# Expert stage of a fused two-layer kernel: turns by VectorE in 32x32 blocks, bounced through memory, in place of TensorE's transposes

### What does this kernel compute?

```python
xf = layernorm(x).reshape(T, D)                # T = 8192 tokens, D = 128
shared = silu(xf @ Ws_up) @ Ws_down
aff = xf @ centroids.T                         # E = 64
_, idx = top_k(aff + expert_biases, 8)
w = sigmoid(take_along_axis(aff, idx, axis=1))
w = w / (sum(w, axis=-1, keepdims=True) + 1e-08)
cw = zeros((T, E)).at[arange(T)[:, None], idx].add(w)
h = silu(einsum('td,edf->etf', xf, W_up))
routed = einsum('etd,te->td', einsum('etf,efd->etd', h, W_down), cw)
x = x + shared + routed
```

### What does the change do?

Three turns are taken out of TensorE's queue. Rows and sums: VectorE transposes in 32x32 blocks, SyncE stores the result to memory in pieces of 512 bytes a row, so placed that one load of the whole brings the blocks to their places. Gates: VectorE transposes in blocks, and two stores put the blocks where they belong in `gates_scratch`. ScalarE's copies out of PSUM go, with one copy from the loaded tile left. GpSimd marks the chosen experts (the difference to the array with the chosen replaced by -3.0e38, then the smaller of this and 1) instead of VectorE's not_equal. The constant 1e-8 is a 65th column of the array that is summed, instead of an instruction of its own. In step 2 the last down product stands before the up products. The norm of chunk c + 2 comes in step 1 instead of 12, and in the first chunk the routing runs three steps later. Chunk 0 keeps TensorE's transposes.

```diff
+    def turn_rows(self, dve, c):
+        at_least(dve, self.norms.normed, c + 1)
+        self.nc.vector.transpose(self.x_turned.rearrange("p (b j i) -> p b j i", b=4, j=4),
+                                 self.norms.xn.rearrange("p j (b i) -> p b j i", b=4)).then_inc(self.rows_turned, 1)
+
+    def store_rows(self, sp, c, blocks=range(4)):
+        at_least(sp, self.rows_turned, c)
+        at_least(sp, self.x_loaded, 16 * (c - 1))
+        for b in blocks:
+            place = self.x_scratch[32 * b:32 * b + 32].rearrange("i (a r) -> a i r", a=4)
+            sp.dma_start(place, self.x_turned[:, b * P:(b + 1) * P]).then_inc(self.x_stored, 16)
+
+    def load_rows(self, sp, c):
+        at_least(sp, self.x_stored, 64 * c)
+        at_least(sp, self.affine, c)
+        at_least(sp, self.turned_out, c)
+        at_least(sp, self.x_low, c)
+        sp.dma_start(self.xs.rearrange("p a r -> p (a r)"), self.x_scratch).then_inc(self.x_loaded, 16)
+
+    def store_sums(self, sp, yT, y_out, c, blocks):
+        at_least(sp, y_out, c + 1)
+        at_least(sp, self.y_loaded, 16 * c)
+        for a in blocks:
+            place = self.y_scratch[32 * a:32 * a + 32].rearrange("k (b r) -> b k r", b=4)
+            sp.dma_start(place, yT[:, a * P:(a + 1) * P]).then_inc(self.y_stored, 16)
+
+    def load_sums(self, sp, y_added, c):
+        at_least(sp, self.y_stored, 64 * (c + 1))
+        at_least(sp, y_added, c)
+        sp.dma_start(self.y_rows, self.y_scratch).then_inc(self.y_loaded, 16)
...
-    def compare(self, dve, c):
-        at_least(dve, self.marked, c + 1)
-        self.nc.vector.tensor_tensor(self.chosen, self.rep, self.biased, ALU.not_equal).then_inc(self.compared, 1)
+    def compare(self, pool, c):
+        wait_apart(pool, self.marked, c + 1, self.idle["pool"])
+        self.nc.gpsimd.tensor_tensor(self.chosen, self.biased, self.rep, ALU.subtract).then_inc(self.compared, 1)
+        wait_apart(pool, self.compared, 2 * c + 1, self.idle["pool"])
+        self.nc.gpsimd.tensor_scalar(self.chosen, self.chosen, 1.0, None, ALU.min).then_inc(self.compared, 1)
...
-        self.nc.vector.tensor_reduce(self.wsum, self.w_top, AX.X, ALU.add).then_inc(self.added_up, 1)
-
-    def add_eps(self, dve, c):
-        wait_apart(dve, self.added_up, 2 * c + 1, self.idle["dve"])
-        self.nc.vector.tensor_scalar(self.wsum_e, self.wsum, 1e-8, None, ALU.add).then_inc(self.added_up, 1)
+        self.nc.vector.tensor_reduce(self.wsum, self.w_row, AX.X, ALU.add).then_inc(self.added_up, 1)
...
+    def turn_gates_in_blocks(self, dve, c):
+        at_least(dve, self.gates, c + 1)
+        self.nc.vector.transpose(self.gT.rearrange("p (b a i) -> p b a i", b=2, a=4),
+                                 self.cw.rearrange("p a (b i) -> p b a i", b=2)).then_inc(self.g_out, 1)
...
     def store(self, sp, c, b):
-        wait_apart(sp, self.g_out, c + 1, self.idle["sp"])
-        sp.dma_start(self.scratch[b], self.cwF.rearrange("e j t -> e (j t)")).then_inc(self.stored, 16)
+        at_least(sp, self.g_out, c + 1)
+        for half in range(2):
+            place = self.scratch[b, 32 * half:32 * half + 32].rearrange("i (j r) -> j i r", j=4)
+            sp.dma_start(place, self.gT[:, half * P:(half + 1) * P]).then_inc(self.stored, 16)
...
# SyncE, step i of chunk c
+                    if i == 9 and c > 0:
+                        routing.load_sums(sp, y_added, c - 1)
+                    if i == 15 and exists(c + 2):
+                        routing.load_rows(sp, c + 2)
                     wait_apart(sp, gated, c * FULL + (i + 1 - SPREAD), idle["sp"])
                     routing.spread_gates(sp, (r // GROUPS) % 3, i)
+                    if i in (6, 7) and c > 0:
+                        routing.store_sums(sp, yT, y_out, c - 1, (2 * i - 12, 2 * i - 11))
+                    if 10 <= i < 14 and exists(c + 2):
+                        routing.store_rows(sp, c + 2, (i - 10,))
...
# VectorE
+                def y_turn(c):
+                    at_least(dve, down_done, (c + 1) * GROUPS)
+                    at_least(dve, routing.y_stored, 64 * c)
+                    nc.vector.transpose(yT.rearrange("p (a j i) -> p j a i", a=4, j=4),
+                                        py[:].rearrange("p (j a k) -> p j a k", j=4, a=4)).then_inc(y_out, 1)
...
+                    if live(n, 0, turns) and i == 2 and n >= GROUPS:
+                        y_turn(chunk(0) - 1)
...
-                        if i == 6:
-                            routing.compare(dve, c + 1)
+                        if i == 6 + late:
                             routing.invert(dve, c + 1, 0)
...
+                        if i == (FULL - 1 if first else 12):
+                            routing.turn_gates_in_blocks(dve, c + 1)
...
+                    if i == 5 and exists(c + 2):
+                        routing.turn_rows(dve, c + 2)
...
# ScalarE
-                        if i == 2 and not first:
-                            y_copy(c - 1)
...
-                    if i == (1 if first else 0):
-                        routing.turned_copy(act, pt, c + 1)
-                        routing.high_part(act, pt, (r // GROUPS + 1) % 3)
+                    if i == (3 if first else 0):
+                        routing.high_part(act, c + 1, (r // GROUPS + 1) % 3)
...
-                    if i == 13:
-                        routing.gates_copy(act, pt, c + 1)
...
# TensorE
-                        if not (isinstance(n, int) and n < UPS_AHEAD):
+                        if not (isinstance(n, int) and n < UPS_AHEAD) and i != 2:
                             up(n, i, r % 3, (r // GROUPS) % 3)
                     if live(n, RING, turns):
                         down(n - RING, (r - RING) % GROUPS, r % 3, chunk(RING))
+                    if live(n, 0, turns) and i == 2:
+                        up(n, i, r % 3, (r // GROUPS) % 3)
...
-                    if i == 0 and exists(c + 1):
-                        routing.turn_in(pe, pt, c + 1)
-                    if i == (3 if first else 1) and exists(c + 1):
+                    if i == (4 if first else 1) and exists(c + 1):
                         routing.affinities(pe, pt_aff, c + 1)
-                    if i == 4 and not first:
-                        at_least(pe, routing.aff_out, c + 2 if exists(c + 1) else c + 1)
-                        turn_out(c - 1)
-                    if i == 13 and exists(c + 1):
-                        wait_apart(pe, y_added, c, idle["pe"])
-                        routing.turn_gates(pe, pt, c + 1)
```

More of the change, by code:

```diff
@@ L252, in _ @@
                 sp.wait_ge(tables_landed, 16 * len(tables))
-                routing.store(sp, 0, 0)
+                routing.store_first(sp)
                 sp.wait_ge(routing.stored, 16)
@@ L445, in step @@
                         routing.low_part(pool, 0, 0)
+                    if isinstance(t, int) and t == looped + 12:
+                        routing.preset_eps(pool)
                     if isinstance(t, int) and t == looped + 13:
+                        routing.compare(pool, 0)
                         routing.weigh_all(pool, nc.gpsimd, "pool", 0)
@@ L784, in __init__ @@
         self.xs = carve([4, P])
+        self.y_rows = carve([4 * P])
         self.aff = carve([4, E])
@@ L794, in __init__ @@
         self.w_all = carve([4, E])
-        self.w_top = carve([4, E])
+        self.w_row = carve([4, E + 1])
+        self.w_top = self.w_row[:, :, 0:E]
         self.wsum = carve([4])
-        self.wsum_e = carve([4])
         self.wrec = carve([4])
         self.cw = carve([4, E])
-        self.cwF = carve([4, P])[0:E]
+        self.gT = self.gate.rearrange("p j e -> p (j e)")
+        self.cwF = self.y_rows[0:E]
         self.gt = [carve([2, 512]) for k in range(self.SPREAD)]
         assert taken[0] <= 2 * PAIRS * P
+        self.x_turned = norms.xc.rearrange("p j d -> p (j d)")
         self.scratch = nc.dram_tensor("gates_scratch", (3, E, 512), F32, kind="Internal").ap()
+        self.x_scratch = nc.dram_tensor("x_scratch", (P, 512), F32, kind="Internal").ap()
+        self.y_scratch = nc.dram_tensor("y_scratch", (P, 512), F32, kind="Internal").ap()
+        self.rows_turned = sem("r_rows_turned")
+        self.x_stored = sem("r_x_stored")
+        self.x_loaded = sem("r_x_loaded")
+        self.y_stored = sem("r_y_stored")
+        self.y_loaded = sem("r_y_loaded")
         self.turned = sem("r_turned")
@@ L818, in __init__ @@
         self.added_up = sem("r_added_up")
+        self.eps_preset = sem("r_eps_preset")
         self.normaliser = sem("r_normaliser")
@@ L846, in await_turned, with high_part @@
         wait_apart(eng, self.turned, c + 1, self.idle["pool"])
[L848 to L853, removed]
+    def high_part(self, act, c, b):
+        at_least(act, self.x_loaded, 16 * c)
+        self.nc.scalar.copy(self.xh[:, b, :].rearrange("p (j a k) -> p j a k", j=4, a=4),
+                            self.xs.rearrange("p a (j k) -> p j a k", j=4)).then_inc(self.turned_out, 1)
```

(91 more changed lines are left out.)

39 lines of the change are left out of this document (14 added, 25 removed).

### What did one profiled run look like?

How to read it: one execution, slowest core, us unless ns; L and a number is a source line. 1 busy time by engine, 2 the same in 40 slices (tenths; PEclk the granted TensorE clock), 3 DMA queues, 4 the chain that set the end, 5 groups by cost and what they waited for, 6 DMA issues and landing times. The chain is left out here.

```text
span 1231.6 us, 28610 instructions
## 1 busy us (share of the span) xinstructions
PE 1207.8 (98%) x9923; PEld 989.1 (80%) x9923; DVE 1071.3 (87%) x2075; ACT 919.5 (75%) x1598; POOL 746.1 (61%) x828
## 2 busy tenths in 40 slices
PE   8999999999999999999999999999999999999997
PEld 6787887777888888888888888888888878799976
DVE  7999998997798898987988988988879887889996
ACT  5899998887777777777777777777777776777762
POOL 5677777855476565654654755656646523477773
PEclk9999999999999999999999999999999999999999
DMA  6411111108867777677687677677776776111004
GB/s 155 102 36 30 34 30 32 37 14 196 187 172 176 178 182 175 168 182 176 167 193 177 172 184 176 179 175 174 182 176 165 188 187 177 39 31 31 23 2 137
DMA packets 126414, 160.05 MB, mean 130 GB/s; under 512 B 21016, under 2 KB 59744, under 8 KB 126304
## 3 DMA queue, kind: packets, MB, share of 16 engines
q1 hardware_dynamic: 121472, 156.36, 51.3%
q10 hardware_dynamic: 4832, 2.30, 0.7%
HBM read 152.31 MB, written 6.29 MB: 129 GB/s over the span
## 5 line engine op out<-in xcount | busy, mean ns | idle before, releaser
L1084 POOL TENSOR_TENSOR e_ml<-e_m,e_mh 128x1024 fp32r<-128x1024 f32 x80 | 191.9, 2406 | 146.6 <-ACT e_mh L1241 146.6
L1241 ACT CAST e_mh<-e_m 128x1024 fp32r<-128x1024 f32 x256 | 267.5, 1045 | 6.5 <-DVE e_m L1164 6.5
L1231 ACT ACTIVATE shared<-shared 128x1024 f32<-128x1024 f32 x171 | 173.0, 1012 | 132.2 <-PE shared L1269 130.9
L1173 DVE TENSOR_TENSOR e_ml<-e_m,e_mh 128x1024 fp32r<-128x1024 f32 x176 | 241.9, 1374 | 25.8 <-ACT e_mh L1241 25.8
L1164 DVE TENSOR_TENSOR e_m<-shared,raw 128x1024 f32<-128x1024 f32 x171 | 207.2, 1212 | 54.0 <-ACT shared L1231 54.0
L1284 PE MATMUL e_py<-e_mh,wdl 128*128 128x512 f32 x512 | 202.9, 396 | 0.0
L1283 PE MATMUL e_py<-e_mh,wdh 128*128 128x512 f32 x512 | 202.6, 396 | 0.0
L1287 PE MATMUL e_py<-e_ml,wdh 128*128 128x512 f32 x512 | 160.9, 395 | 0.1
L1267 PE MATMUL shared<-r_xh,wuh 128*128 128x512 f32 x349 | 141.4, 405 | 0.1
L1269 PE MATMUL shared<-r_xl,wuh 128*128 128x512 f32 x349 | 137.9, 395 | 0.0
L1268 PE MATMUL shared<-r_xh,wul 128*128 128x512 f32 x349 | 137.9, 395 | 0.0
(11 more groups left out here) (256 smaller groups left out, 2817.5 us busy)
## 6 DMA issues: line engine op xcount, KB each, us to landing
raw<-gates_scratch SPq DMA_DIRECT2D x512, 256.0 KB, 4.2
x_res<-in_x_dram SPq DMA_DIRECT2D x64, 64.0 KB, 1.8
xcT<-in_ctxT_dram SPq DMA_DIRECT2D x64, 64.0 KB, 1.9
held<-in_ctx_dram SPq DMA_DIRECT2D x32, 128.0 KB, 2.1
raw<-in_L_ffn_W_up_dram SPq DMA_DIRECT2D x4, 512.0 KB, 5.0
raw<-in_L_ffn_W_down_dram SPq DMA_DIRECT2D x4, 512.0 KB, 5.8
gates_scratch<-raw SPq DMA_DIRECT2D x16, 128.0 KB, 2.3
out_dram<-t_res SPq DMA_DIRECT2D x8, 256.0 KB, 2.9
```

The lines of the kernel that those rows point to most:

```text
L1084: nc.gpsimd.tensor_tensor(flat(ml[k][:]), flat(m[k][:]), flat(mh[k][:]).bitcast(F32), ALU.subtract).then_inc(m_low[1], 1)
L1173: nc.vector.tensor_tensor(flat(ml[k][:]), flat(m[k][:]), flat(mh[k][:]).bitcast(F32), ALU.subtract).then_inc(m_low[0], 1)
L1231: nc.scalar.activation(flat(pu[k]), flat(pu[k]), ACT.Silu).then_inc(silued, 1)
L1241: nc.scalar.copy(flat(mh[k][:]), flat(m[k][:])).then_inc(m_high, 1)
```

### What were the times without the change?

| | |
|---|---|
| median of 3 | 1233.09 us (1231.79 to 1233.2) |
| profiled execution | 1233.57 us, its span 1231.6 us |
| TensorE (PE) busy | 1207.8 us, 98% |
| VectorE (DVE) busy | 1071.3 us, 87% |
| ScalarE (ACT) busy | 919.5 us, 75% |
| GpSimd (POOL) busy | 746.1 us, 61% |
| SyncE's DMA queue | 121472 packets, 156.36 MB, 51.3% of 16 engines |
| gate loads | 512 of 256 KB, median 4.2 us from issue to landing |

### What was predicted before the run?

The prediction took TensorE, busy for all 200 us in the expert stage, as the limit. It summed 1233.1 - 19.8 (transposes removed) + 4 (losses) = 1217.3 us and predicted 1217 us, 8 times in 10 between 1211 and 1228.

### What happened to the run time?

Change in run time: +0.51%.

The changed kernel takes 1239.89 us (1235.76 to 1240.59, four runs) against 1233.08 us: a ratio of 1.0051, 95% interval 1.0028 to 1.0074. It is 6.8 us slower, where 16 us less were forecast. The profiled execution is the fastest of the four (1235.76 us, span 1234.0), 2.4 us of span above the one before.

A forecast was written before the change was run, and what follows sets the result against it.

The forecast's parts named there:

- TensorE is the limit, and every set of four transposes taken from its queue gives 0.44 us: Expert stage: TensorE busy all 200 us; removing one set starts the next product 0.35 us sooner, 0.44 us in all.
- The 19.8 us: TensorE in the expert stage: three sets of transposes removed in each of 15 chunks, 45 x 0.44 us, all on the path.
- GpSimd gains some 1.5 us of 48, which it has: GpSimd, per chunk: the change adds some 1.5 us of work in 48 us, and it has that time free.
- 3 us lost once, and 1 us elsewhere: First chunk: gates come later, at group 15, and the new ring fills late, 3 us once; another 1 us elsewhere.
- the sum: Whole kernel: 1233.1 - 19.8 + 4 = 1217.3 us, with TensorE's granted clock in the expert stage read as 1.00.
- stays near its old load: VectorE: gives up the comparison and a small addition, gains three block transposes (0.6, 0.6, 0.3 us); load about as before, 175.2 us.
- the comparison given up: VectorE's marking of the chosen experts: dropping it was counted as 2.06 us less work a chunk.
- The way to the other side that was named: Block transposes at twice the price and 512-byte pieces delaying gates' loads: 1.6 us or more a chunk, about 1238 us; slower 0.08.
- the ring: The gates' ring, loaded four groups (11 us) ahead: expected to hold although bounces add about 1 MB to 8 MB a chunk.

### Why was the prediction wrong?

The prediction said 1217 us (1211 to 1228) and faster with a chance of 0.89; the kernel takes 1239.89 us, 0.5% more than before. **The main cause is the schedule that came with the change. GpSimd now norms ahead of its routing and waits there for statistics that VectorE takes only then, which costs TensorE 0.86 us in each of twelve chunks. And the bounced rows and gates of chunk 1 come late, which stops TensorE for 9.2 us more than before in chunk 0 and drops its clock, 14 us in all. With the statistics taken earlier and chunk 1 turned by TensorE, and 43 of the 45 turns still taken off TensorE, the kernel took 1221.84 us, 12.0 us (1.0%) less than the kernel before, which ran beside it at 1233.88 us.**

- *TensorE is the limit, and every set of four transposes taken from its queue gives 0.44 us: right.* With the statistics taken earlier, seven chunks take 46.85 us against 48.25 before, 1.40 less where 3 x 0.44 = 1.32 was forecast. The 19.8 us were there.
- *"GpSimd gains some 1.5 us of 48, which it has": the step that failed.* It priced GpSimd by its busy share, and put the moved norm at nothing. The share was no bound (119 of 200 us before, 130 after); the order in its queue was. The diff moved the norm from step 12 to step 1, and VectorE's statistics for it from steps 11 and 12 to steps 0 and 1. There GpSimd waits 4.16 us for the statistics and works 4.3 us before it comes to the routing, and the low part of group 4 ends too late: TensorE idles 0.6 us and loses 0.86 in all, 12 x 0.86 = 10.3 us. Taking the statistics a chunk earlier, with no work removed and the norm still in step 1, ended this wait in all twelve chunks; that kernel took 1234.24 us, 0.4 us above the kernel before instead of 6.8. Giving the marking back to VectorE left the wait at 0.60 us and the kernel at 1238.38 us, so the added marking was not the cause.
- *"3 us lost once, and 1 us elsewhere": mis-sized, it was 14 us.* In chunk 0 TensorE idles for 9.9 us in all (0.57 + 0.66 + 0.43 + 1.04 + 3.93 + 3.27) against 0.7 before, so 9.2 more. Ahead of the longest wait the bounced rows come only at 292.95 us, and the norm then stands ahead of the routing and the low part; ahead of the next, 3.27 us, the gates are turned at 332.8 and usable at 341.0 us. After the waits the granted clock falls, 4.0 us. From the first product of the experts to the last down product of chunk 1 it is 116.8 us against 106.9 before; six sets of transposes (2.6 us) are gone from this stretch and six up products (1.4 us) stand behind it, so 9.9 + 2.6 + 1.4 = 14 us are lost. With chunk 1 alone turned by TensorE the kernel took 1229.61 us, 5.0 below the kernel before instead of 6.8 above.
- *The clock had no term in the sum.* After the two long waits the granted clock fell (0.76 in one stretch of 10 us): 20 products ran at 1.2 GHz, 0.43 us apart instead of 0.23, 4.0 us lost; before the change it stayed at 1.00 in the whole stage. With chunk 1 turned by TensorE the four mean clocks were 0.999 or 1.000, and the runs lay within 2.1 us. Of the changed kernel the three runs without a profile were 3.8 to 4.8 us longer than the profiled one, at mean clocks of 0.994, 0.988 and 0.988 against 0.995. Where they lost it is not shown: the kernel before too had runs at 0.994, up to 1236.2 us.
- *The sum redone for the profiled executions:* -19.8 + 10.3 + 14.0 = +4.5 us. From the first product of the experts to the end the trace has 958.3 us against 953.7, so +4.6. The spans differ by only 2.4 us since the attention stage ahead of it ended 2.2 us earlier in this execution; that start lay between 275.7 and 278.9 us in traces of kernels with the same attention stage, and in the trace before the change the granted clock was 0.85 between 10 and 20 us, where it was 1.00 after it. So this part is chance and no gain of the change.
- *VectorE "stays near its old load": wrong, though it cost little here.* It went from 175.2 to 188.1 us of 200. The block transposes came near their estimates (0.70, 0.68 and 0.44 us for 0.6, 0.6 and 0.3). But the comparison given up had little work of its own in its 2.05 us: the same instruction in another place of the queue took 0.80 us. And two instructions that stayed grew, the addition of the sums from 0.68 to 1.44 us and the last low part (the shared expert's) from 0.69 to 1.68. Once the statistics were in time, VectorE became the next wait, behind late gates.
- *The way to the other side that was named did not happen,* though its 1238 us (by its own terms 1233.1 - 19.8 + 24 = 1237) lie near the measured time. Transposes did not cost twice the estimate, and of the gates' loads (median 4.9 us to landing instead of 4.2) only three kept VectorE waiting, 7.8 us in all, all in the first 60 us of the stage. Behind that the ring held, but only in this kernel with its longer chunks. With the statistics taken earlier VectorE waited for gates again, 24 times and 21.8 us in all between 350 and 1020 us, and the loads took 5.8 us to landing. With a blocked queue it broke down: when an edit made SyncE wait up to 8.5 us a chunk for turned rows, VectorE waited 97 us for gates and the kernel took 1324.84 us.

What stays open: seven chunks of the fastest kernel, the one with early statistics and chunk 1 by TensorE, take 47.4 to 48.7 us and not 46.85. In five of them TensorE waits 0.35 to 0.51 us for VectorE's turn of the sums, each time behind a wait of VectorE for gates of 1.84 us or more; shorter such waits hold up nothing. At the end of the longest chunk VectorE waits 2.37 us at the same place of its queue, which the profile puts down to ScalarE, and TensorE 1.63 us; the chunk behind it, 48.4 us, runs in part at a lower clock (0.91 in one stretch of 10 us). Why the gates are late in some chunks and not in others, and what it would give to take the bounces out of their queue, was not tried.

### What carries over to other kernels?

Taking work off the limiting engine pays only if everything that feeds it still comes in time. For each thing that a diff moves, not only for what it adds, read who waits for what stands behind it in that in-order queue, and by how much it was early. Price the start apart from the steady state: a ring or a bounce that has slack later has none when the stage begins, and a wait of a few us costs more than itself where the clock falls behind it. The time of one instruction in a trace may be waiting inside it; look at the smallest instance before counting it as a saving.

### What did the runs show of the hardware?

VectorE's instructions with two operands in SBUF grow while GpSimd works. In the timeline of the changed kernel:

```profile
533.29 1.29 POOL L897 TENSOR_TENSOR r_xl<-raw,r_xh 128x512 fp32r<-128x512 f32 x1 [2.60 <-ACT r_xh L890]
533.46 1.67 DVE L1253 TENSOR_TENSOR e_mh<-e_m,e_mh 64x512 fp32r<-64x512 f32 x1
```

and the same instruction where GpSimd is idle:

```profile
342.30 0.69 DVE L1253 TENSOR_TENSOR e_mh<-e_m,e_mh 64x512 fp32r<-64x512 f32 x1
```

The difference, 0.98 us, is about what was left of GpSimd's instruction (1.12 us). So it is throughout the trace: the thirteen of these instructions that start while GpSimd works take 1.67 to 1.69 us, the three with GpSimd idle 0.69. The addition of the sums took 0.68 us with one operand in PSUM and 1.43 at the least with both in SBUF, always with GpSimd at work (its order of reading changed too, so this alone proves nothing), while the block transposes, with one input, never took over 0.71 us. The Trainium skill, page "GPSIMD Engine Reference", section "1. Specifications", says that GpSimd shares its SBUF interfaces with VectorE and that they contend when a VectorE instruction has two SBUF inputs; the trace agrees. The Trainium skill's page "SBUF — State Buffer", section "Terms", says that the pair of ports is held for a whole instruction and the loser fully blocks; 0.98 us beside 1.12 us left of GpSimd's instruction fits that, and no run here tested it apart.

GpSimd's instructions vary too: between 450 and 850 us the norm's last one took 1.04 us on average in the kernel before and 1.84 in the changed one, and the one ahead of it 1.66 and 1.05.
